# Five row tiles in place of six for the first half of a vision transformer block, with a new order of the engines' work

## The edit

The rows up to the first norm are no longer held in the six groups but in five tiles. Tiles 0 to 3 have 128 rows: the three pictures of a group and the first 14 tokens of one of pictures 12 to 15. Tile 4 has the last 24 tokens of these four pictures, 96 rows. From the transposed rows on the groups are as before; groups 4 and 5 wait for all five tiles. The values go from the normalised rows to a scratch in device memory and from there, by picture, to their places. The residuals of pictures 12 to 15 are gathered by DMAs into a tile of their own. Tile 4's position rows are added by a product. The programs of the five engines are put in a new order, with eight more keep_warm products.

```diff
+TILES, TILE = 5, 128
+EXTRA = TILE - GT
+REST = S - EXTRA
+SPLIT = B - (TILES - 1)
+def tile_rows(t):
+    return TILE if t < TILES - 1 else (TILES - 1) * REST
+def tile_tokens(t):
+    if t < TILES - 1:
+        return [*range(GT * t, GT * t + GT), *range((SPLIT + t) * S, (SPLIT + t) * S + EXTRA)]
+    return [(SPLIT + j) * S + EXTRA + i for j in range(TILES - 1) for i in range(REST)]
+def tiles_of(g):
+    return g + 1 if g < TILES - 1 else TILES
+def norm_rows(g, norm):
+    return rows(g) if norm else tile_rows(g)
...
-            patch_rows(5)
+            sp.dma_start(posf[:, TILE + D:], pos[:, TILE + D:]).then_inc(in_pos_last, 16)
             sp.dma_start(rws[:], rw).then_inc(in_rw, 16)
             sp.dma_start(b1s[:], b1).then_inc(in_b, 16)
             sp.dma_start(b2s[:], b2).then_inc(in_b, 16)
-            def values(g):
-                if g == 0:
+            def rows_out(t):
+                sp.wait_ge(xv_done, t + 1)
+                if t < TILES - 1:
+                    sp.dma_start(scratch[GT * t:GT * t + GT, :], xv[0:GT, t, :]).then_inc(in_rows_out[t], 16)
+                    r = (SPLIT + t) * S
+                    sp.dma_start(scratch[r:r + EXTRA, :], xv[GT:TILE, t, :]).then_inc(in_rows_out[t], 16)
+                else:
+                    r = SPLIT * S
+                    sp.dma_start(scratch[r:TOK, :].rearrange("(j s) d -> j s d", s=S)[:, EXTRA:S, :],
+                                 xv[0:tile_rows(t), t, :]).then_inc(in_rows_out[t], 16)
+            def values(t):
+                if t == 0:
                     sp.wait_ge(vz_ready, 1)
-                sp.wait_ge(xv_done, g + 1)
+                if t < TILES - 1:
+                    sp.wait_ge(in_rows_out[t], 32)
+                    b, n = GB * t, GB
+                else:
+                    sp.wait_ge(in_rows_out[t], 16)
+                    b, n = SPLIT, TILES - 1
                 for f in range(2):
-                    for b in range(pics(g)):
-                        sp.dma_start(vz[S * f:S * f + S, FIRST[g] + b, f, :],
-                                     xv[S * b:S * b + S, g, 128 * f:128 * f + 128]).then_inc(in_v[g], 16)
+                    sp.dma_start(vz[S * f:S * f + S, b:b + n, f, :],
+                                 scratch[S * b:S * (b + n), 128 * f:128 * f + 128].rearrange(
+                                     "(b s) d -> s b d", s=S)).then_inc(in_v[t], 16)
+            def first_residuals(j):
+                sp.wait_ge(hb_done, j + 1)
+                r = S * (j % 2)
+                sp.dma_start(hx[r:r + EXTRA, j // 2, :], hb[GT:TILE, j, :]).then_inc(in_hx[j // 2], 16)
+            def last_residuals(j):
+                sp.wait_ge(hb_done, TILES)
+                r = S * (j % 2) + EXTRA
+                sp.dma_start(hx[r:r + REST, j // 2, :], hb[REST * j:REST * j + REST, TILES - 1, :]).then_inc(
+                    in_hx[j // 2], 16)
...
             weights1(0)
             weights2(0)
             values(0)
+            rows_out(1)
             values(1)
+            rows_out(2)
+            values(2)
             weights1(1)
-            values(2)
+            rows_out(3)
+            first_residuals(0)
             values(3)
+            first_residuals(1)
+            first_residuals(2)
+            rows_out(4)
+            first_residuals(3)
             weights2(1)
             values(4)
-            values(5)
+            for j in range(TILES - 1):
+                last_residuals(j)
             for e in range(2, E):
                 weights1(e)
                 weights2(e)
...
             half_variance(2, 0)
             centring()
+            divide_weights(0)
+            value_rows(2)
+            residual(1)
             half_variance(3, 0)
-            divide_weights(0)
-            residual(1)
             divide_weights(1)
+            value_rows(3)
             residual(2)
             half_variance(4, 0)
-            value_rows(2)
             divide_weights(2)
-            value_rows(3)
             residual(3)
-            half_variance(5, 0)
-            divide_weights(3)
             value_rows(4)
             residual(4)
+            divide_weights(3)
             divide_weights(4)
-            residual(5)
             half_variance(0, 1)
             divide_weights(5)
             half_variance(1, 1)
-            value_rows(5)
             divide_weights(6)
             divide_weights(7)
             half_variance(2, 1)
...
+            def take_tile(t):
+                n, g0 = tile_rows(t), SPLIT * S
+                act.wait_ge(xnt_ps[0], t + 1)
+                turned = bank[T_BANK[0][t]][:, 0:2 * n].rearrange("p (c t) -> p c t", c=2)
+                if t < TILES - 1:
+                    nc.scalar.activation(xnT[:, :, g0 + S * t:g0 + S * t + EXTRA], turned[:, :, GT:TILE], ACT.Copy)
+                    nc.scalar.activation(xnT[:, :, GT * t:GT * t + GT], turned[:, :, 0:GT], ACT.Copy).then_inc(
+                        xnt_done[0], 1)
+                else:
+                    nc.scalar.activation(xnT[:, :, g0:TOK].rearrange("p c (j s) -> p c j s", s=S)[:, :, :, EXTRA:S],
+                                         turned.rearrange("p c (j s) -> p c j s", s=REST), ACT.Copy).then_inc(
+                        xnt_done[0], 1)
             def take_xnT(g, norm):
                 n = rows(g)
...
             log_variance(0, 0)
             first_rstd(0, 0)
-            take_xnT(0, 0)
             take_wqk()
+            take_tile(0)
             log_variance(1, 0)
             first_rstd(1, 0)
-            take_xnT(1, 0)
+            take_tile(1)
+            spread_k(1, 0)
+            spread_k(1, 1)
+            weights(0)
             log_variance(2, 0)
             first_rstd(2, 0)
-            spread_k(1, 0)
-            spread_k(1, 1)
             spread_k(1, 2)
             spread_k(1, 3)
-            weights(0)
-            take_xnT(2, 0)
+            weights(1)
+            take_tile(2)
             log_variance(3, 0)
             first_rstd(3, 0)
-            weights(1)
+            take_wc()
+            take_pT(0)
             spread_k(2, 0)
             spread_k(2, 1)
+            weights(2)
             spread_k(2, 2)
-            take_wc()
             spread_k(2, 3)
-            weights(2)
-            take_xnT(3, 0)
-            take_pT(0)
+            take_tile(3)
             log_variance(4, 0)
             first_rstd(4, 0)
             spread_k(3, 0)
...
-            log_variance(5, 0)
-            take_xnT(4, 0)
-            first_rstd(5, 0)
+            take_tile(4)
...
+                    if g < TILES - 1:
+                        dve.wait_ge(hb_done, g + 1)
+                        rest = hb[0:n, g, :]
+                    else:
+                        dve.wait_ge(in_hx[g - TILES + 1], 64)
+                        rest = hx[0:n, g - TILES + 1, :]
+                    nc.vector.tensor_tensor(h[0:n, g, :], bank[O_BANK[g]][0:n, 0:D], rest,
                                             ALU.add).then_inc(h_done[1], 1)
...
             normalise(1)
+            row_max(0)
+            subtract_max(0)
             add_rows(2, 0)
             row_stats(2, 0)
             mean_var(2, 0)
-            row_max(0)
+            weight_sums(0)
             newton_square(2, 0)
+            weight_factors(0)
             newton_apply(2, 0)
-            subtract_max(0)
             normalise(2)
+            row_max(1)
+            subtract_max(1)
             add_rows(3, 0)
             row_stats(3, 0)
-            weight_sums(0)
-            row_max(1)
             mean_var(3, 0)
-            subtract_max(1)
-            newton_square(3, 0)
-            weight_factors(0)
-            newton_apply(3, 0)
-            normalise(3)
             weight_sums(1)
             row_max(2)
+            newton_square(3, 0)
             weight_factors(1)
+            newton_apply(3, 0)
             subtract_max(2)
+            normalise(3)
             add_rows(4, 0)
             row_stats(4, 0)
             weight_sums(2)
...
             row_max(3)
             newton_square(4, 0)
             weight_factors(2)
+            newton_apply(4, 0)
             subtract_max(3)
-            add_rows(5, 0)
-            newton_apply(4, 0)
-            row_stats(5, 0)
             normalise(4)
-            mean_var(5, 0)
             weight_sums(3)
             row_max(4)
-            newton_square(5, 0)
             weight_factors(3)
             subtract_max(4)
-            newton_apply(5, 0)
             add_rows(0, 1)
-            normalise(5)
             row_stats(0, 1)
             row_max(5)
             weight_sums(4)
...
+                if g == TILES - 1 and ks[-1] == KF - 1:
+                    pe.wait_ge(in_pos_last, 16)
+                    last = mm(bank[PATCH_BANK[g]][0:n, 0:D], posf[:, TILE + D:TILE + D + n], posf[:, TILE:TILE + D],
+                              False, True)
                 if ks[-1] == KF - 1:
                     last.then_inc(patch_done, 1)
```

(153 more changed lines are left out.)

3 lines of the change are left out of this document (1 added, 2 removed).

## What the kernel has to compute

```python
h = einsum('bnf,df->bnd', patches(x), W_lin) + b_lin          # 16 x 36 x 768 -> 256
h = concat([class_token, h]) + position_embeddings
h = concat([cls_tok, h])                                       # 16 x 38 x 256
# attention, per head of 16 channels
q, k, v = n @ Wq * s, n @ Wk * s, n @ Wv                       # n = layernorm(h), s = 256 ** -0.25
h = h + softmax(causal(q @ k.T)) @ v @ Wu.T + bu
# experts, per picture: each takes its best 10 of 38 tokens
scores = softmax(layernorm(h) @ router_w.T)
gate, idx = top_k(scores.T, 10)
h = h + scatter(gate * (gelu(tokens[idx] @ w1 + b1) @ w2 + b2))
```

## The kernel as it stood

| | |
|---|---|
| median of three runs | 151.4 us |
| profiled execution | 151.44 us, span 149.4 us |
| TensorE products busy | 143.4 us (96%) |
| VectorE busy | 67.2 us (45%) |
| ScalarE busy | 60.5 us (41%) |
| GpSimd busy | 36.1 us (24%) |
| granted TensorE clock | 0.999 |
| chain that ended last | 82% TensorE, 7% VectorE, 5% DMA |

### Its profile

How to read it: one execution, slowest core, us unless ns; L and a number is a source line. 1 busy time by engine, 2 the same in 40 slices (tenths; PEclk the granted TensorE clock), 3 DMA queues, 4 the chain that set the end, 5 groups by cost and what they waited for, 6 DMA issues and landing times.

```text
span 149.4 us, 3505 instructions
## 1 busy us (share of the span) xinstructions
PE 143.4 (96%) x1392; PEld 126.7 (85%) x1392; DVE 67.2 (45%) x207; ACT 60.5 (41%) x163; POOL 36.1 (24%) x54
## 2 busy tenths in 40 slices
PE   6989999999999999999999999999999999999991
PEld 4757767667789788799999999999998999999970
DVE  1054889999999488950412011110255210202152
ACT  0313258686876635326541705234134053250040
POOL 8224405676374977080000000000000000000000
PEclk9999999999999999999999999999999999999999
DMA  5999918011621999000510956839360000000005
GB/s 137 351 389 384 372 44 291 7 26 36 218 102 41 309 384 399 24 0 4 197 83 13 342 211 215 347 70 421 92 263 0 4 0 0 2 0 4 0 19 148
DMA packets 7328, 22.23 MB, mean 149 GB/s; under 512 B 1184, under 2 KB 4624, under 8 KB 5264
## 3 DMA queue, kind: packets, MB, share of 16 engines
q1 hardware_dynamic: 6192, 20.66, 38.6%
q10 hardware_dynamic: 1120, 1.35, 2.7%
HBM read 20.76 MB, written 0.62 MB: 143 GB/s over the span
## 4 chain that ended last, share of the span: by engine, by line
PE 82%; DVE 7%; DMA 5%; SPq 2%; issue 2%; ACT 1%; DVEq 0%
PE psum L1026 82%; DMA xps<-xp_dram 5%; DVE hb L1005 2%; DVE xn L661 1%; SPq L237 1%; DVE pr L684 1%; DVE mx L677 0%; DVE stat L637 0%; DVE sc L744 0%; DVE rstd L655 0%; ACT lex L489 0%; DVE zr L755 0%; DVE nt L649 0%; SPq L245 0%; SPq L238 0%
## 5 line engine op out<-in xcount | busy, mean ns | idle before, releaser
L596 ACT ACTIVATE km<-psum,b1s 128x160 f32<-128x160 f32 x64 | 25.2, 394 | 42.3 <-PE psum L1026 36.8
L1026 PE MATMUL psum<-tokT,w1s 128*128 128x160 f32 (+2 forms) x264 | 38.4, 298 | 0.0
L1026 PEld LDWEIGHTS psum<-tokT,w1s 128*128 128x128 f32 x264 | 36.2, 190 | 0.1
L1026 PE MATMUL psum<-km,w2s 128*128 128x160 f32 x256 | 35.9, 299 | 0.0
L1026 PEld LDWEIGHTS psum<-km,w2s 128*128 128x128 f32 x256 | 35.2, 190 | 0.2 <-issue 0.2
L992 DVE TENSOR_SCALAR xps<-psum,b2s 128x120 f32<-128x120 f32 x16 | 5.5, 343 | 50.5 <-PE psum L1026 50.5
L1026 PE MATMUL psum<-front,xps 128*114 128x256 f32 (+1 forms) x60 | 15.8, 387 | 0.6 <-DMA xps<-xp_dram 0.6
L1026 PEld LDWEIGHTS psum<-front,xps 128*114 128x114 f32 (+1 forms) x60 | 8.9, 165 | 3.7 <-DMA xps<-xp_dram 1.4
L335 POOL TENSOR_TENSOR pr<-pr,wrec 128x608 f32<-128x608 f32 x8 | 9.7, 1208 | 8.5 <-DVE wrec L698 8.4
L434 ACT ACTIVATE xnT<-psum 128x228 f32<-128x228 f32 (+1 forms) x12 | 4.0, 335 | 9.2 <-PE psum L1026 9.1
L447 ACT ACTIVATE km<-psum,const 128x228 f32<-128x228 f32 (+1 forms) x20 | 7.2, 420 | 0.5 <-PE psum L1026 0.5
(11 more groups left out here) (106 smaller groups left out, 179.2 us busy)
## 6 DMA issues: line engine op xcount, KB each, us to landing
w1s<-w_dram SPq DMA_DIRECT2D x8, 1024.0 KB, 7.5
w2s<-w_dram SPq DMA_DIRECT2D x8, 1024.0 KB, 4.9
xps<-xp_dram SPq DMA_DIRECT2D x3, 342.0 KB, 7.1
vz<-xv SPq DMA_DIRECT2D x32, 19.0 KB
front<-fr_dram SPq DMA_DIRECT2D x3, 185.0 KB, 3.6
front<-fr_dram ACTq DMA_DIRECT2D x3, 185.0 KB, 3.8
xps<-xp_dram SPq DMA_DIRECT2D x2, 228.0 KB, 8.0
out_dram<-hb SPq DMA_DIRECT2D x4, 112.0 KB, 2.0
```

Of the source, the lines that this page charges most:

```text
L596: nc.scalar.activation(gT[:, e % 2, c, :], bank[F1_BANK[i % 4]][:, 0:SLOTS], ACT.Gelu, bias=b1s[:, e * NH + c:e * NH + c + 1]).then_inc(ge ...
L1026: return nc.tensor.matmul(out_, lhsT, rhs, start=start, stop=stop, **kw)
```

## Expected

TensorE and VectorE, full in turn from first patches to router, were taken as the bound. The fourth pair's 4.2 us delay less the sixth tile's 1.8 leaves 2.4, taken as 2.1 after absorption: 153.5 us, range 150.0 to 156.2.

## Measured

The edit cost 3.3% of the run time.

The changed kernel takes 157.09 us (median of four runs, 156.44 to 161.57) against 151.38 us before: a ratio of 1.0332, 95% interval 1.0279 to 1.0384, so slower by about 5 us.

A forecast was written before the change was run, and what follows sets the result against it.

The forecast's parts named there:

- The chain of the fourth pair: TensorE, ScalarE and VectorE before the fourth pair's scores: these begin at 32.0 in place of 27.78, 4.2 us late.
- the whole 1.8 us of the sixth tile: VectorE: six operations of the removed tile, estimated at 1.8 us, come off the 4.2 us delay, leaving 2.4.
- 0.3 more as absorbed: After the fourth pair: some of the remaining 2.4 us is absorbed further on, so 2.1 us is taken.
- The scratch trips are off the path: Values' trips through device memory: no cost, as nothing reads them for many microseconds.
- The rival: Waits shorter than chained, VectorE stays full: the sixth tile's 1.8 us come off, 149.6 us; chance of faster overall 0.27.

The follow-up runs named there:

- the fourth pair's order: Changed kernel with tile 4's last products put ahead of tile 3's transposes and group 2's key copies ahead of the third exponential: 159.59 us.
- both orders mended: Changed kernel with tile 4's products and group 2's key copies moved ahead, and scratch and value transfers ahead of residuals and expert 1's weights: 153.0 us, ratio 1.0095.
- the first of these two kernels: Changed kernel with only the sync engine's list altered, scratch and value transfers ahead of residuals and expert 1's weights: 156.72 us, ratio 1.035.

## Looking back

### Why the prediction had the direction and missed the size

- **The main cause.** The kernel became 5 us slower mainly because the new order of the engines leaves TensorE without work twice between 18 and 31 us: 1.85 us for the second pair's key copies and 2.35 us for group 2's, as ScalarE runs exponentials between the key copies and TensorE's later patch products stand behind the wait. The fourth pair's maximum comes at 33.5 us (35.2 where the clock dipped), not at 28.99. With the sync engine's list mended (the scratch trips ahead of expert 1's weights and of the residuals) the kernel took 156.7 us; with tile 4's last products and the key copies moved ahead as well it took 153.0 us, TensorE's wait of 2.35 us was 0.41, and the eighth pair's maximum was 1.1 us late (45.45 against 44.35) where at full clock it had been 3.5 to 4.1.
- **The chain of the fourth pair** (third subtraction, exponential, two key copies, transposes, patch products, keep-warms: its scores at 32.0 in place of 27.78) was right. Where the clock held, TensorE's timeline has these scores at 32.26, and the fourth maximum at 33.49, 4.5 us late; forecast were 4.2.
- **Taking the whole 1.8 us of the sixth tile off that delay, and 0.3 more as absorbed, was the step that failed first.** VectorE did lose the work, 1.7 us of busy time. Where the clock held, 1.0 us of it came off: the fifth maximum was 3.5 us late (36.86 against 33.37) after the fourth had been 4.5 late, as the sixth tile's addition and statistics had stood between the two. Its normalisation had stood between the fifth and the sixth; there VectorE now stood 1.08 and 0.33 us for TensorE, and the sixth maximum was still 3.5 us late (40.83 against 37.33). Nothing was absorbed further on, as the eighth was 3.5 us late too (47.88 against 44.35). Forecast were 2.1 us.
- **"The scratch trips are off the path, as nothing reads them for many microseconds" was wrong.** In an execution at full clock, with the weights of experts 2 to 7 held back, the last tile's rows were ready at 37.7 us and the seventh pair waited 1.30 us for them, until 54.70. The sync engine, which waits in its one list for each write to land, wrote them out at 43.50 and issued the read at 47.21, behind 1 MB of expert 1's weights. With the fourth pair's order mended alone the wait was 3.15 us; it went when the scratch trips were put ahead of expert 1's weights and the residuals. How much of it the weights caused and how much the waits in the list was not measured apart.
- **The clock was left out.** Two waits of TensorE of about 2 us each were followed by between 3 and 4 us at half speed in an execution of 157.01 us. From the second to the fourth maximum it took 13.8 us there and 11.4 us in one at full clock: 2.4 us for the dips.
- **These losses do not simply add up.** At full clock the eighth maximum was 4.1 us late and the wait for the values made it 5.5 at the first expert product (156.75 us). With the dips the eighth maximum was 5.7 us late, no wait for values is seen, and 5.8 us arrive (157.01 us). By my reading that is why moving the values forward alone gave nothing (156.7 us): the order, and a dip of the clock, still held TensorE as long. Mending the fourth pair's order alone brought TensorE to the values too early; it took 155.5 us in one execution and 158.6 to 161.9 in three, and 161.7 us with the weights of experts 2 to 7 held back as well, against 156.7 with only these held back. Behind its wait of 3.15 us the clock was 0.50 for over 9 us.
- **The rival** (149.6 us if VectorE stays full) did not come about. Its condition fails: at full clock VectorE stood 1.43 us ahead of the third maximum and 2.55 us ahead of tile 4 for TensorE.
- **Open.** The kernel with both orders mended is still 1.4 us slower than the one before on the same chip (153.0 against 151.6 us). The 1.85 us wait for the second pair's keys is the one left on TensorE. That it is the cause was read from the timeline and not tried.

### What to carry to other kernels

Before the work that a change removes is taken off the end, ask whether its engine is still full in the new order; where the chain now runs through another engine's waits, the removed work is worth nothing (here 1.0 us of 1.8 came off). A value that goes through memory is as late as the list of the engine that issues it: count every wait and every large transfer ahead of it in that list, not only its own trip. When two paths end at the same place, mending one shows nothing or looks harmful, so the test is to mend both and each alone.

### What the runs showed of the hardware

- A wait of TensorE of 1.85 us at the same place was followed by a stretch at half the granted clock in the execution of 157.01 us (0.50 from 22 to 25 us) and by none in the other profiles, the clock staying at 1.00 from 20 to 26 us. One of 3.15 us was followed by half the clock for over 9 us (0.50 from 55.5 to 65 us). I had expected neither from waits this short.
- A write of 96 rows of 1 KB to device memory held its reader back 4.4 us with the DMA engines almost idle (share 0.08 from 35 to 40 us, 0.13 from 40 to 45), and 5.3 us in the kernel with both orders mended; in the first of these two kernels the 1 MB transfers of the experts' first weights landed in a median of 6.8 us.
